# Three moves around the start of attention: third group's loads, maxima in pairs among V's matmuls, unread matmuls in group 0

## The diff under test

SyncE issues the loads of the third group (`qst`, `kst`, `vg` number 2) among the stores of units 4 and 8 and not in group 0. In V's tiles, two of the four maxima stand after the second of the four K steps and two after the last. The low part of the last unit comes after the sixth maximum of group 0 on VectorE (m = 37) and not ahead of the group. In the first two half steps of group 0, TensorE computes two 128 x 128 fp32 products ahead of each score, into the bank that the score then overwrites; nobody reads them.

```diff
--- before.py
+++ after.py
@@ -410,8 +410,10 @@
             for u in range(2, NU):
                 store_parts(u)
                 if u == 4:
-                    for c in range(2):
+                    for c in range(3):
                         load_v(0, c)
+                if u == 2 * KC:
+                    load_stack(0, 2)
                 if u == 10:
                     load_nm(0, 0)
             for k in range(2):
@@ -458,14 +460,14 @@
 
             def group(i, c):
                 last = isinstance(i, int) and 3 * i + c + 2 >= NGRP
-                if not last:
+                if not last and 3 * i + c > 0:
                     at_least(sp, score_done, i, 192, 64 * c)
                     load_stack(i, c + 2)
                 if isinstance(i, int) and 3 * i + c == NGRP - 1:
                     sp.wait_ge(st_o, 128 * (NGRP - 2))
                 if not (isinstance(i, int) and 3 * i + c == 0):
                     store_o(i, c - 1)
-                if not last:
+                if not last and 3 * i + c > 0:
                     at_least(sp, pv_done, i, 48, 16 * c)
                     load_v(i, c + 2)
                 if not (isinstance(i, int) and 3 * i + c + 1 >= NGRP):
@@ -1224,7 +1226,8 @@
                     dve.wait_ge(abs_all, 1)
                     ts(thr[:, :], psum[:, 2, 0:3], 1.0 / (D * HID), THRESH, ALU.mult, ALU.mult)
                     nc.vector.tensor_scalar(nthr[:, :], thr[:, :], -1.0, None, ALU.mult).then_inc(thr_ready, 1)
-                lo_part(u)
+                if u < NU - 1:
+                    lo_part(u)
                 if u + 1 < NU:
                     first_maxima_of("u", u + 1, 0, 2)
                 if u + 2 < NU:
@@ -1240,6 +1243,8 @@
                 if g + 1 < NGRP:
                     for m in range(32, 64):
                         maximum(i, c + 1, m)
+                        if g == 0 and m == 37:
+                            lo_part(NU - 1)
                     reduce_maxima(i, c + 1)
                     if g + 2 < NGRP:
                         maximum(i, c + 2, 0)
@@ -1561,6 +1566,8 @@
                     pe.wait_ge(v_ready, t - 1)
                 for k in range(KC):
                     last = mm(psum[:, v_bank(t), :], x1t[:, k, P * t:P * t + P], wqkv_sb[:, 2 * KC + k, :], start=(k == 0), stop=(k == KC - 1))
+                    if k == 1:
+                        first_maxima_of("v", t, 0, 2)
                 last.then_inc(v_done, 1)
 
             for q in range(4):
@@ -1620,7 +1627,7 @@
             project_unit(1)
             for t in range(NT):
                 project_v(t)
-                first_maxima_of("v", t)
+                first_maxima_of("v", t, 2)
             for u in range(2, NU):
                 if u == 13:
                     pe.wait_ge(abs_sum, 1)
@@ -1636,6 +1643,11 @@
                 k = slice(RT * r, RT * r + SR + 2)
                 at_least(pe, exp_done, i, 192, 64 * c + e - 2)
                 mm(psum[:, score_bank(c, e), :], kst[c % 3][k, p, P * kt:P * kt + P], qst[c % 3][k, p, a * HALF:a * HALF + HALF], start=True, stop=True).then_inc(score_done, 1)
+
+            def keep_clock_before(e):
+                at_least(pe, exp_done, 0, 192, e - 2)
+                for _ in range(2):
+                    mm(psum[:, score_bank(0, e), 0:P], ident, ident, start=True, stop=True)
 
             def gather(i, c, kt, a, quarters=(0, 1)):
 
@@ -1664,6 +1676,8 @@
                     kt, a = h // 2, h % 2
                     ahead_by = 1 if h < KT else 2
                     for k in range(4):
+                        if g == 0 and h < 2:
+                            keep_clock_before(4 * h + k)
                         if g + ahead_by < NGRP:
                             maximum(i, c + ahead_by, 4 * ((h + KT) % (2 * KT)) + k)
                         scores(i, c, 4 * h + k)
```

## What the kernel has to compute

```python
x = L0_attn_x                                     # (2, 1024, 512)
x = _layernorm(x + _L0_attn_ref(x, ...))          # convolution block
x = _layernorm(x + _L0_ffn_ref(x, ...))           # experts with low-rank parts
x = _layernorm(x + _L1_attn_ref(x, w_q, w_k, w_v, w_o))
x = _layernorm(x + _L1_ffn_ref(x, ...))           # ternary gate, up, down

def _L1_attn_ref(x, w_q, w_k, w_v, w_o):
    q, k, v = (proj(w_q), proj(w_k), proj(w_v))   # (2, 32, 1024, 16)
    scores = jnp.einsum('bhqd,bhkd->bhqk', q, k) / jnp.sqrt(16)
    attn = jax.nn.softmax(scores, axis=-1)
    out = jnp.einsum('bhqk,bhkd->bhqd', attn, v)
    return jnp.einsum('bse,oe->bso', out.transpose(0, 2, 1, 3).reshape(B, S, 512), w_o)
```

## Where the time went without the edit

| | |
|---|---|
| time, median of 3 | 1577.96 us |
| profiled execution, its span | 1579.35 us, 1577.5 us |
| busy: PE, DVE, ACT, POOL | 95%, 65%, 52%, 22% |
| maxima on DVE (L1154) | 1024, 636.1 us in all |
| V tiles with maxima (5 to 15) | 336.78 to 392.2 us |
| wait of the first maximum for kst from DRAM | 0.9 us, at 336 us |
| units 2 to 15 | 394.05 to 489.8 us |
| in a unit: a pair of maxima starts, the next unit matmul starts | 480.18, 480.61 us |
| one unit's low part on DVE (L1147) | 1.23 us |
| DMA busy share, 444 to 480 us | 0.45, 0.39, 0.30 |
| granted clock 492 to 504, 504 to 516, 516 to 528 us | 0.52, 0.50, 0.84 |

### One profiled run, no edit

One profiled execution on the slowest core, in us unless ns is written; L12 is line 12 of the kernel. 1 busy time (PEld: TensorE's weight loads), 2 busy tenths in 40 slices (PEclk: granted clock), 3 DMA queues, 4 the chain that ended last, 5 costly groups with the idle time before them and its releaser, 6 DMA issues.

```text
span 1577.5 us, 25181 instructions
## 1 busy us (share of the span) xinstructions
PE 1494.6 (95%) x9628; PEld 810.1 (51%) x9628; DVE 1031.5 (65%) x1827; ACT 825.8 (52%) x1464; POOL 341.6 (22%) x276
## 2 busy tenths in 40 slices
PE   5889899978999999999999999999999999999995
PEld 2555564433674333333333333333346888888884
DVE  5755645226666999999999999997056225242523
ACT  2434531243334788888888888889912222222221
POOL 3222110101002666666650221001210000000000
PEclk9999899999997999999999999999999999999998
DMA  9500201396946344444443554331663001010100
GB/s 306 95 13 0 81 0 55 136 252 197 256 175 171 82 100 98 100 102 98 99 84 66 121 134 92 64 63 35 180 188 134 1 0 54 1 54 0 37 18 27
DMA packets 94504, 148.62 MB, mean 94 GB/s; under 512 B 11248, under 2 KB 54416, under 8 KB 94384
## 3 DMA queue, kind: packets, MB, share of 16 engines
q1 hardware_dynamic: 80824, 105.90, 27.1%
q0 software_dynamic: 13424, 40.84, 8.9%
q10 hardware_dynamic: 136, 0.28, 0.1%
HBM read 100.35 MB, written 46.63 MB: 93 GB/s over the span
## 4 chain that ended last, share of the span: by engine, by line
PE 54%; DVE 23%; issue 17%; POOL 3%; ACT 1%; DMA 1%; SPq 0%; DVEq 0%; POOLq 0%; ACTq 0%
DVE mx L1154 19%; PE psum L1716 11%; PE psum L1729 6%; PE psum L1652 5%; PE psum L1521 5%; PE psum L1695 3%; PE psum L1509 3%; PE psum L1563 3%; PE psum L1638 3%; POOL rstd L545 2%; PE psum L1552 2%; PE psum L1554 2%; PE psum L1553 2%; PE psum L1501 1%; PE psum L1386 1%
## 5 line engine op out<-in xcount | busy, mean ns | idle before, releaser
L1154 DVE TENSOR_REDUCE mx<-psum 128x1 f32<-128x512 f32 x1024 | 636.1, 686 | 68.3 <-PE psum L1521 68.3
L805 ACT ACTIVATE probs<-psum 128x512 f32<-128x512 f32 x1024 | 554.7, 597 | 88.1 <-PE psum L1638 45.0
L1521 PE MATMUL psum<-kst,qst 48*128 48x512 f32 x1024 | 379.7, 458 | 10.3 <-DVE mx L1154 10.3
L1638 PE MATMUL psum<-qst,kst 50*128 50x512 f32 x1024 | 378.4, 459 | 0.0
L1652 PE MATMUL psum<-probs,vg 128*32 128x256 f32 x4096 | 331.2, 396 | 0.0
L1521 PEld LDWEIGHTS psum<-kst,qst 48*128 48x128 f32 x1024 | 154.1, 187 | 232.5 <-issue 190.6
L1716 PE MATMUL psum<-x3h,tern_sb 128*128 128x512 f32 x512 | 199.3, 389 | 0.8 <-DVE x3l L1289 0.8
L1716 PE MATMUL psum<-x3l,tern_sb 128*128 128x512 f32 x512 | 199.2, 389 | 0.0
L1652 PEld LDWEIGHTS psum<-probs,vg 128*32 128x32 f32 x4096 | 81.4, 108 | 177.8 <-issue 100.6
L1638 PEld LDWEIGHTS psum<-qst,kst 50*128 50x128 f32 x1024 | 157.6, 186 | 20.5 <-ACT probs L805 10.4
L1318 DVE SCALAR_TENSOR_TENSOR hid<-psum,pc,sg 128x512 f32<-128x512 f32 x64 | 48.0, 751 | 176.2 <-ACT sg L838 176.2
(11 more groups left out here) (217 smaller groups left out, 1590.3 us busy)
## 6 DMA issues: line engine op xcount, KB each, us to landing
qk_dram<-parts SPq DMA_DIRECT2D x16, 1024.0 KB, 4.1
wabs<-tern POOLq DMA_DIRECT2D x24, 512.0 KB, 5.3
qst<-qk_dram SPq DMA_DIRECT2D x96, 128.0 KB, 4.7
kst<-qk_dram SPq DMA_DIRECT2D x96, 128.0 KB, 7.2
wraw<-tern POOLq DMA_DIRECT2D x24, 512.0 KB, 4.1
v_dram<-vpad SPq DMA_DIRECT2D x16, 512.0 KB, 3.4
vg<-v_dram SPq DMA_DIRECT2D x16, 512.0 KB, 6.9
x1t<-x_feat SPq DMA_DIRECT2D x4, 1024.0 KB, 10.0
```

What stands on the lines that cost most here:

```text
L805: nc.scalar.activation(probs[GH * (kt % 2) + 2 * p + r][:, a * HALF:a * HALF + HALF], psum[:, score_bank(c, e), :], ACT.Exp, scale=DK ** - ...
L1154: nc.vector.tensor_reduce(mx[c % 2][:, j, qt, a:a + 1], psum[:, max_bank(c, m), :], AX.X, ALU.max).then_inc(mx_read, 2)
L1521: mm(psum[:, max_bank(c, m), :], qst[c % 3][k, p, P * qt:P * qt + P], kst[c % 3][k, p, a * HALF:a * HALF + HALF], start=True, stop=True).t ...
L1638: mm(psum[:, score_bank(c, e), :], kst[c % 3][k, p, P * kt:P * kt + P], qst[c % 3][k, p, a * HALF:a * HALF + HALF], start=True, stop=True) ...
```

## Forecast, written ahead of the run

VectorE was taken to bound the attention groups, with maxima of 0.62 us each, and TensorE group 0 at half clock. From 1578 us, 6 for V and 9 for group 0 came off: 1563 us, range 1555 to 1574.

## On the chip

Run time went down by 0.51%.

| | before | changed |
|---|---|---|
| median of 20 runs each, side by side | 1579.51 us | 1570.31 us |
| ratio | 1 | 0.9949, 95% interval 0.9927 to 0.997 |
| profiled execution, its span | 1579.35, 1577.5 us | 1570.69, 1568.9 us |
| mean granted clock of that execution | 0.980 | 0.986 |

The kernel is 8 us faster by the ratio (0.51% of 1579.5; the medians are 9.2 us apart), where 15 were predicted. The ratio leaves out an execution that took over 1.5% longer than the fastest of its kernel. The two profiled executions differ by 8.6 us, and the difference can be followed stretch by stretch (ends taken at the same instruction in both; the last column is changed minus before). The turn of a group is the instruction in its middle with which TensorE transposes the reduced maxima of the next group; group 15 has none.

What follows compares the result with a forecast made beforehand.

Steps and rivals of the forecast that it cites:

- 6 from V's maxima in pairs: V stage: 7.4 us off 11 tiles, 1.7 us more waited for the key stack, perhaps 0.5 to 1.5 back; net 6 us.
- 9 from group 0: Group 0: the clock stays up, VectorE needs 21.6 us, unread matmuls add about 1.5 us; gain about 9 us.
- the zero for the earlier loads: Third group's loads: moved to DMA 30 to 45% busy, first reader half a group later today too; 0 us.
- The stand that the prediction blamed: Group 0's start: TensorE stands 2.07 us behind the last unit's low part, then the clock is at half until 519.8 us.
- the first pair's longer wait for the key stack: V's first pair: meets the key stack half a tile earlier, so 1.7 us more are waited there.
- the way into the units: From V into the units: may give 0.5 to 1.5 us back.
- The term per tile: V's tiles: two pairs at about 0.66 us each replace a 1.77 us wait; some 0.67 us off each of 11 tiles.
- its way to a slower kernel: Clock falls at once, unread matmuls cost 13 us, new loads or denser V stage delay stores: 1588 us; slower 0.05.

## Looking back

### Why the prediction was wrong in size

The prediction said 15 us faster: 6 from V's maxima in pairs, 9 from group 0, nothing for the earlier loads. Measured were 8 us (ratio 0.9949, and 0.9944 in a second series), about half. The time itself, 1570.3 us, lies inside the predicted 1555 to 1574. The direction was right, and so was the way in which the two gains come about; both gains came out smaller than they were put down, and the zero for the earlier loads was a wrong step and not only a wrong size.

In what follows, V's tiles are counted from 0 and its first maxima stand in tile 5, a pair is two of a tile's four maxima, the key stack is what they read from DRAM, the units are the 14 projections after V, and a group's turn is the transposition of the next group's maxima in its middle.

**The main cause of the gain is the clock in group 0.** Before, TensorE stood 2.07 us at the group's start and ran at half clock for 27 us; changed, it stays at 2.4 GHz, and the stretch to the group's turn takes 24.5 us and not 32.2. That is 7.7 of the 8.6 us between the two profiled executions. With V's maxima as before and the rest of the change in place, the kernel is still faster, 0.9967 (0.9936 to 0.9997), with 24.5 us in group 0. The pairs bring the second part, 3.2 us from tile 5's first matmul to unit 2 (60.2 against 63.4), and alone they leave group 0 at 32.2 us. The order of the two parts is read from the traces. The ratios alone do not show it: with the pairs alone the kernel reached 0.9934 (0.9897 to 0.9971), and in its profiled execution the pairs brought 8.7 us, as the half clock at tile 5 ended early.

**Group 0: 9 us predicted, 7.7 measured.** The prediction let the half clock follow from TensorE's stand of 2.07 us behind the last unit's low part, and took that to be gone with the low part moved and the unread matmuls in place. VectorE then bounds the group at 21.6 us, and the unread matmuls were taken to cost 1.5 us more. They cost more: a step with them takes 1.07 us against VectorE's 0.6, VectorE waits 0.38 us for each of five maxima (1.9 us), and the first maximum reaches it 1.1 us after the group's start and not 0.6, as it does without the unread matmuls. That is 2.4 us.

That the clock would hold was right. In all six profiled executions with the unread matmuls it was at full for the group's first 20 us, and in all three without it fell within 4 us of the group's start. The stand that the prediction blamed is not needed for that: without the unread matmuls, and with the low part moved, the clock fell at 492 us though TensorE had stood nowhere longer than 0.4 us. The Trainium skill, in "TensorE: Matmul & The Clock Gate", Part 1, says that the default state is throttled and that activity releases it. The traces agree in that it is TensorE's own work that decided here: the same group start fell to 1.2 GHz without the unread matmuls and stayed at 2.4 GHz with them.

Which of the two moves brings the time is not settled. With the unread matmuls and the low part put back ahead of the group, group 0 took 24.3 us. With the low part moved and without the unread matmuls it took 25.0 us, since the half clock lasted only 10 us that time. Each is one execution, and the ratios, 0.9930 and 0.9963, are not to be told from the whole change.

**V: 6 us predicted, 3.7 measured from the first maximum to unit 2.** The prediction took 0.67 us off each of 11 tiles, 7.4 us, and 1.7 us for the first pair's longer wait for the key stack; that is 5.7, and the 6 came of an uncertain 0.5 to 1.5 us at the way into the units. That last gain did come, as 1.3 us in the units (94.5 with the pairs alone against 95.8), where a half clock of 3.4 us fell away, but the loads ate it up. The term per tile was right, 4.7 us a tile against 5.4, so 7.1 us over ten tiles. What was mis-sized is tile 5, where the first pair meets the key stack before it has landed: from the first maximum to tile 6 it takes 5.2 us against 1.8, a loss of 3.4 us and not 1.7. The half clock, which had no term, is 2.4 us of the loss: the next half tile takes 3.78 us instead of 1.98, and two pairs 0.3 more each. The fall does not come from that wait. TensorE stands 4.7 to 6.1 us for ScalarE ahead of tile 5 in every one of these kernels, and the clock falls there. Where tile 5 ran through (three executions), it was back 4.4 to 4.8 us after the tile's first matmul; where the pair stood in its middle and waited 1.9 to 2.8 us for the keys (five executions), 11.5 to 12.0 us after it. In one execution, of the kernel with the pairs alone, it was back before the wait and stayed, and V took 51.0 us. With tile 5's maxima left whole, TensorE waited 0.41 us with the clock back already, the stretch from tile 5's first matmul to unit 2 took 56.4 us instead of 60.2, and the kernel reached 0.9901 (0.9868 to 0.9934): this one tile held back 3 to 4 us of the predicted gain.

**The earlier loads: 0 predicted, a loss of 1.3 to 3.6 us in the units.** The step that failed read the DMA engines' share of 30 to 45% as room. The 12 loads of the third stack fill the engines at some 135 GB/s, so the stores of the units' parts queue behind them; ScalarE waited 7.66 us for one, TensorE stood 1.59 us, and in three of six executions the clock fell as well. With those loads back in group 0 the wait is gone and the units take 94.4 us; with them early and the pairs in place they took 96.1 to 98.0, and without the pairs 97.1 against 95.8. The Trainium skill, in "DMA: Bandwidth & Descriptors", section "Queues, rings and completion order", says that descriptors of one issuing engine are consumed in ring order on each DMA engine; loads and stores here are all issued by SyncE, and the store that came late was issued right behind the loads, at 446.6 us, so the trace agrees. The prediction did name such a delay, but only on its way to a slower kernel and not in its sum.

The other half of that step failed too, the other way: the loads were called indifferent for group 0, as their first reader came late enough. It did in a group of 32 us. In the faster group, with the stack loads left in their old place, TensorE waited 4.0 us for the keys, the clock fell, and 11 us were lost over two groups. So in that execution the early loads were worth more than they cost in the units; its ratio, 0.9960 (0.9923 to 0.9997), does not show it.

**What was left out: the clock in group 8.** A reciprocal of 1.7 us on VectorE holds up the maxima there, and after it the clock stayed up in four of the nine profiled executions and was at half for 3, 14, 20, 27 and 51 us in the others. Group 8 took 42.1 us in the profiled run of before, 43.6 in that of the changed kernel, 54.3 in that with the pairs alone. That is 1.4 of the missing microseconds between the two profiles. The changed kernel run again had 42.1 too, so it is most likely chance and not the change. The kernel before also proved to be at 1579.5 us over 20 runs rather than 1578.0 over three.

In sum, between the two profiled executions: -0.8 up to the first maximum, -3.7 in V, +2.0 in the units, -7.7 in group 0, +1.4 in the later groups make -8.6 us before rounding. Of these, 1.2 us lie ahead of tile 5, where the kernels are the same, and are chance.

### What to carry to other kernels

When work is pulled forward, look at what has landed by then and at the clock on the way there. Here a wait of 2 to 3 us that fell into a stretch already at half clock cost its own length and some 7 us more at half clock, and one of 1.6 us met at full clock cost only its length. Leave the first tile alone where it would wait. A DMA share under one half does not mean that a burst of loads is free; ask at what rate such loads fill the engines and which store is issued behind them. And when a stretch gets faster, the loads that were early enough for it have to be looked at again.

### What the runs showed of the hardware

- The granted clock fell to 0.5 with TensorE standing at most 0.4 us at a time, when it had only products with 48 or 50 rows of weights, one pair every 0.6 us. Two 128 x 128 fp32 products ahead of each score held it at 1.0. Whether it is their rows or the time they fill was not tried. That was not expected; I had put the fall down to the stand of 2.07 us.
- A second stand while the clock was at half went with a longer half clock. After a stand of 5.6 to 6.1 us for ScalarE the clock was back 4.4 to 4.8 us after tile 5's first matmul where the tile ran through (three executions), and 11.5 to 12.0 us after it where the tile was cut by a wait of 1.9 to 2.8 us (five).
- How long the clock stayed at half varied from execution to execution: in group 0 it was 10 us without the unread matmuls and 27 us in the kernel before and in that with the pairs alone, and in group 8 from nothing to 51 us:

```profile
866.00:872.00 6.00, 6.00 (x38) 1.81 (x36) 3.86 (x6) 3.25 (x6) 0.81 (x1) 0.50 0.94 221
872.00:878.00 6.00, 6.00 (x36) 1.88 (x36) 3.58 (x6) 3.20 (x6) 2.23 (x4) 0.50 0.35 113
```

These are windows of group 8 in the kernel with the pairs alone. The runs of the kernel before bear it out: over 29 runs beside the last experiments, the one with a mean clock of 0.989 took 1567.7 us and the three at 0.972 took 1587.0 to 1589.6.
- Loads of 128 KB into 16 partitions each filled the 16 DMA engines at some 135 GB/s, while the stores of parts ran at 347 and more at the same share.
